# Waiting for each tile's four indirect stores before the next four are issued

### Which function is being tuned?

```python
def ffn(x):                                   # x: 1024 x 256, after a layer norm
    shared = (silu(g) * u) @ shared_down.T    # g, u: halves of x @ shared_gate_up.T (704 each)
    shared = shared * sigmoid(x @ sgate_w.T)
    topk_w, topk_ids = top_k(softmax(x @ gate_w.T), 4)      # 16 experts
    for e in range(16):
        coef = sum(where(topk_ids == e, topk_w, 0.0), axis=-1)
        acc += ((silu(x @ w1[e].T) * (x @ w3[e].T)) @ w2[e].T) * coef[:, None]
    return shared + acc

x = x + 0.5 * ffn(layernorm(x))
x = x + attention(layernorm(x))
x = x + 0.5 * ffn(layernorm(x))
```

### Which lines change?

GpSimd, ahead of the four stores of a tile of tokens, waits until all stores of the tiles before it have landed, those of the earlier layer included. For the first tile of the first layer there is no wait. Nothing else is changed; `wait` issues a wait if the value is above zero.

```diff
                 pool.wait_ge(s_fill, 16)
                 pool.wait_ge(s_pos, f + 1)
                 for t in range(NT):
+
+                    wait(pool, s_disp, 16 * TOPK * (NT * f + t))
                     for r in range(TOPK):
                         pool.indirect_dma_start(
                             out=slots_dram[:, :], out_offset=bass.IndirectOffsetOnAxis(ap=pos[:, t, r:r + 1], axis=0),
```

### Where does the old version spend its time?

One profiled execution on the slowest core, in us unless ns is written; L12 is line 12 of the kernel. 1 busy time (PEld: TensorE's weight loads), 2 busy tenths in 40 slices (PEclk: granted clock), 3 DMA queues, 4 the chain that ended last, 5 costly groups with the idle time before them and its releaser, 6 DMA issues.

```text
span 550.9 us, 6992 instructions
## 1 busy us (share of the span) xinstructions
PE 458.5 (83%) x1898; PEld 304.1 (55%) x1898; DVE 235.9 (43%) x700; ACT 122.2 (22%) x352; POOL 226.5 (41%) x188
## 2 busy tenths in 40 slices
PE   4979749999999999518968887984999999999950
PEld 2746325566666666313657854642656666666630
DVE  5471003344444454373675567111134544454434
ACT  2301001122222222215634530000012222222200
POOL 0027750065556556500044204774006566555640
PEclk9989959999999999957979988997899999999985
DMA  8999879056666566450000000333005666566646
GB/s 282 344 364 363 221 276 313 21 97 104 102 108 110 101 106 109 54 154 0 0 1 0 2 2 31 114 113 104 0 21 101 104 108 109 100 106 103 111 51 226
DMA packets 48791, 65.18 MB, mean 118 GB/s; under 512 B 5147, under 2 KB 44955, under 8 KB 48027
## 3 DMA queue, kind: packets, MB, share of 16 engines
q1 hardware_dynamic: 32147, 43.36, 25.1%
q0 software_dynamic: 16608, 21.37, 24.2%
HBM read 30.94 MB, written 33.77 MB: 117 GB/s over the span
## 4 chain that ended last, share of the span: by engine, by line
PE 72%; DVE 9%; DMA 6%; another core or an unknown queue 3%; DVEq 3%; issue 3%; ACT 1%; SPq 1%; POOL 0%; POOLq 0%
PE ps L350 20%; PE ps L368 14%; PE ps L325 8%; PE ps L305 7%; PE ps L310 5%; PE ps L357 5%; PE ps L336 4%; DVEq L200 3%; PE ps L416 3%; DMA back<-sums 2%; DMA xs<-slots 2%; PE ps L479 2%; PE ps L281 1%; DMA sums<-ar,idx 1%
## 5 line engine op out<-in xcount | busy, mean ns | idle before, releaser
L683 POOL DMA_INDIRECT sums<-ar,idx x94 | 145.4, 1547 | 161.9 <-DVE ar L859 119.7
L350 PE MATMUL ps<-W,ar 128*128 x376 | 131.5, 472 | 1.2 <-issue 1.2
L368 PE MATMUL ps<-W,ar 88*128 x376 | 97.0, 380 | 1.4 <-DVE ar L852 1.4
L672 POOL DMA_INDIRECT slots<-XR,pos x64 | 63.8, 996 | 77.2 <-DMA slots<-zeros 36.2
L846 DVE SCALAR_TENSOR_TENSOR ar<-ps,xs,ar 128x176 f32<-128x176 f32 x94 | 37.7, 401 | 104.4 <-issue 80.8
L350 PEld LDWEIGHTS ps<-W,ar 128*128 128x128 f32 x376 | 63.7, 189 | 25.6 <-issue 2.1
L325 PE MATMUL ps<-WS,ar 128*128 128x256 f32 (+1 forms) x192 | 53.5, 428 | 28.9 <-DVE ar L761 26.8
L558 ACT ACTIVATE ar<-ps 128x176 f32<-128x176 f32 x94 | 29.9, 318 | 188.1 <-PE ps L350 186.2
L368 PEld LDWEIGHTS ps<-W,ar 88*128 88x128 f32 x376 | 64.0, 190 | 7.4 <-issue 1.9
L325 PEld LDWEIGHTS ps<-WS,ar 128*128 128x128 f32 (+1 forms) x192 | 39.9, 212 | 46.6 <-issue 30.8
L305 PE MATMUL ps<-XT,WS 128*128 128x512 f32 x96 | 51.0, 657 | 0.0
(11 more groups left out here) (130 smaller groups left out, 387.7 us busy)
## 6 DMA issues: line engine op xcount, KB each, us to landing
xs<-slots SPq DMA_DIRECT2D x94, 138.0 KB
slots<-zeros SPq DMA_DIRECT2D x1, 6486.0 KB, 31.1
W<-w SPq DMA_DIRECT2D x4, 1408.0 KB
sums<-zeros SPq DMA_DIRECT2D x4, 1152.0 KB
back<-sums SPq DMA_DIRECT2D x16, 256.0 KB, 3.1
W<-w SPq DMA_DIRECT2D x1, 2816.0 KB
sums<-ar,idx POOLq DMA_INDIRECT x94
WS<-wsh SPq DMA_DIRECT2D x1, 1408.0 KB, 9.4
```

Of the source, the lines that this page charges most:

```text
L350: mm = pe.matmul(ps[:, 4 + i % 2, 0:2 * FE], xt[i % 2][:, k * P:(k + 1) * P], w, start=k == 0, stop=k == KD - 1)
L368: mm = pe.matmul(ps[:, 2 + i % 2, 0:D], ht[i % 2][:, c * P:(c + 1) * P], w, start=c == 0, stop=c == 1)
L672: pool.indirect_dma_start(out=slots_dram[:, :], out_offset=bass.IndirectOffsetOnAxis(ap=pos[:, t, r:r + 1], axis=0), in_=XR[:, t, :], in_o ...
L683: pool.indirect_dma_start(out=sums_dram[f][a][:, :], out_offset=bass.IndirectOffsetOnAxis(ap=idx[:, i:i + 1], axis=0), in_=ys[i % NY], in_ ...
```

### How fast was the old version?

| | before |
|---|---|
| median of 3 runs | 556.47 us (555.43 to 557.45) |
| profiled execution: time, span | 552.67 us, 550.9 us |
| TensorE matmul busy, mean granted clock | 458.5 us (83%), 0.924 |
| VectorE, ScalarE, GpSimd busy | 235.9, 122.2, 226.5 us |
| stores to the slots (line 672): count, mean | 64, 996 ns |
| TensorE at line 325 waits for VectorE, 30 to 120 us | 15.4 us in 3 waits |
| the same, 320 to 420 us | 11.4 us in 2 waits |

### What happened to the run time?

Change in run time: +0.82%.

The changed kernel takes 558.64 us (median of 34 runs, 555.98 to 561.89) against 554.49 us (34 runs, 549.33 to 561.49) for the kernel before: ratio 1.0082, interval 1.0063 to 1.0101. It is slower by 0.8%, where 544.5 us had been forecast.

A forecast was written before the change was run, and what follows sets the result against it. The prediction took late ScalarE and VectorE answers to hold up TensorE's shared-expert units during unbroken stores. From 556.5 us it took 11.5 (second layer) and 0.5 (first layer), giving 544.5 us, range 534 to 566.

The forecast's parts named there:

- the lateness and its cure: Beside the shared expert, unbroken store streams make ScalarE and VectorE late (13.6 us lost in second layer); four at a time will not.
- the second layer's price: Second layer's dispatch lengthens: a store lands in 2.47 us, a tile takes 6.3 us, eight 50 us; net gain about 11.5 us.
- the first layer's landing: First layer, beside the weights: a store lands in 3 to 5 us, slots begin between 97 and 105, gain nothing to 2 us.
- The rival named: Lateness comes from the stores as such, lasting until the last has landed in both layers: about 580 us; slower given 0.26.

### Why was the prediction wrong?

**The main cause.** The kernel went from 554.49 to 558.64 us because the change costs 14.1 us in the first layer and takes away only 10.5 in the second. In the first layer GpSimd must see a tile's four stores land before it issues the next, while the weights are still arriving and the sums are being cleared: its waits are 6.2, 17.7, 6.2, 2.2, 1.8, 1.8 and 1.8 us, 37.6 in all, and the last store goes out at 111.86 us instead of 77.08. TensorE, done with the shared expert at 87.2 us, idles 29.4 us for the first slot tile. Of the 34.8 us by which the last store moved, 14.1 show, because before the change TensorE, held up in the shared expert, did not come to the slots until 102.51 us. With the waits in the second layer alone the kernel took 551.11 us, 1.8% less than the kernel before on the same chip (0.9821, 0.9738 to 0.9904).

**What held: the lateness and its cure.** The prediction said that an unbroken stream of stores makes ScalarE and VectorE late in the shared expert's 12 units (the lateness), and that breaking it every four stores ends this. In the changed kernel the units keep their 5.16 us in both layers. With the waits in the second layer alone TensorE waits 17.8 us for VectorE at once in the first. With up to eight stores allowed under way the first layer, whose stream was still broken, runs evenly, and the second, whose stream was not, has ScalarE waiting 18.5 us. And a mere 1.4 us fill between the tiles of stores, without a wait for the landing, cures both layers: 538.43 us, 0.9595 of the kernel before on the same chip. The number of stores under way is not the cause: at most two were enough for the lateness in the second layer of the kernel before, and almost nine did no harm in the first with the fill. What the two engines wait for in that time is not shown: the rows name no releaser. Nor is it shown whether the break or the lower mean rate of stores is the cure, since every cure had both.

**What held: the second layer's price.** A store's landing was read off as 2.47 us and the gain forecast as 11.5 us; GpSimd's waits there are 1.7 to 2.0 us each beyond the issue and the gain is 10.5. The Trainium skill, "DMA: Bandwidth & Descriptors", section "Anatomy of one DMA — SWDGE (gpsimd) path", fits such a transfer as 2.0 us and its bytes at 436 GB/s, by estimate 2.3 us for the 141 KB of a store. The trace comes near it where the DMA engines are otherwise idle (2.7 to 2.9 us from the issue of a tile's last store to the next tile's first, 3.7 once), and not beside the weights.

**The step that failed: the first layer's landing.** The prediction put a store's landing there at "3 to 5 us by estimate", from a DMA share of 1.03 and no row of such a landing, ended the dispatch between 92 and 102 us, and took the first layer for a gain of nothing to 2 us. Measured from the issue of a tile's last store to the next tile's first it is 7.2, 18.6 and 7.2 us in the first three waits, and 2.7 to 3.2 in the other four: 44.3 us for seven, where the estimate gives 21 to 35. This term, short by up to 13.6 us in one wait, turned a gain into a loss, because each wait adds its whole length to a chain that ends in the slot loads. The working had a slip besides: eight tiles of 3 x 1.27 + 5 us from 37.4 on end at 108 us and not at 102, so the prediction's own upper figure already meant a loss in the first layer. That 558.64 us lies within its range of 534 to 566 us is luck: the range was wide, and its sum had the sign of the first layer wrong.

**What the long landing goes with.** Taking the clearing of the buffers of sums out of that stretch left a wait of 19.0 us and cut the fourth tile's from 6.2 to 1.8. Moving the load of W2 (the experts' second weight, 2.8 MB on 88 partitions) to the end of SyncE's list moved the long wait with it, from the third tile (5.6 us then) to the fifth (13.3 us). In the changed kernel, with W2 moved and with W2 split in two, the long wait ends 1.7 to 1.8 us after W2's last DMA packet. So it is W2's load that the stores land behind. The Trainium skill, "DMA: Bandwidth & Descriptors", section "Why a DMA increments its semaphore by 16 and not by 1", has by its rule a transfer of 88 partitions run on 11 engines only; the trace agrees with that (share 0.77, falling to 0.48, against 0.84 to 0.97 with W2 split into 80 and 8 partitions). But the split shortened the wait only to 14.9 us, so few engines are only a part of it. A row of W2 takes its engine 2.26 us: by estimate 18 us for eight rows on each of 11 engines (21.2 us measured from W2's first packet to its last) and 12 us for 88 rows spread evenly over 16 (17.8 us with the split).

**What was left out of the sum.** After TensorE's last matmul at 87.2 us its granted clock fell to the lower level (0.50 from 88.5 to 122.7 us), and four matmuls of the first slot tile then take 2.71 us where they took 1.45; by 122.6 us 1.9 us are lost, of 2.1 up to the second layer.

**The rival named.** A loss was foreseen only as lateness that lasts until the last store has landed (580 us). That did not happen: with the waits no unit is late in either layer. The loss came by the term for the first layer's landing.

### What carries over to other kernels?

A wait for a transfer's landing costs what the landing takes in that stretch, beside the traffic of that stretch; a figure read where the DMA engines are idle does not carry over to one where weights arrive. If a stream has only to be broken, break it with something of known length on the issuing engine (1.4 us here, 538.43 us against 562.12) and leave the landing to the consumer's one wait at the end. And when the same code runs in two stages, sum them apart: here the stages moved by -10.5 and +14.1 us.

### What did the runs show of the hardware?

32 indirect stores issued every 1.27 us without a break make ScalarE and VectorE late, though neither has part in them. In the four such streams traced the shared expert took 13 to 22 us longer than beside broken ones; the lateness began after some 15 to 20 stores and ended within about 6 us of the last one's issue. In the kernel before ScalarE's rows of the second layer read

```profile
358.30 0.59 ACT L547 ACTIVATE ar<-ps 64x512 f32<-64x512 f32 x1 [4.56 <-PE ps L305]
366.62 0.60 ACT L547 ACTIVATE ar<-ps 128x512 f32<-128x512 f32 x1 [7.73 <-remote]
383.54 1.09 ACT L547 ACTIVATE ar<-ps 128x512 f32<-128x512 f32 x2 [16.32 <-remote]
```

with the first store at 337.48 and the last at 378.50. The second layer has no other traffic in that stretch, so contention for bandwidth is not likely (111 GB/s at 1.27 us per store of 141 KB, where the first layer's dispatch moved 354 GB/s). The lateness varies from run to run (14.7 and 21.7 us in two traces of the same first-layer stream), and the kernel before spreads over 12.2 us in its 34 runs, the changed one over 5.9. The link that makes the engines late was not found.

A DMA packet of 32,768 bytes (a row of W2) held its engine for 2.26 us and one of 11,264 bytes for 0.42 us, medians of the changed kernel's trace: 14.5 against 27 GB/s. From the issue of a tile's last store to the next tile's first, 2.7 us passed on otherwise idle engines and 18.6 us beside such long rows.
